# A six-layer decoder of 16 sequences: TensorE products split over two column tiles, attention in halves of eight heads, and a new order of work on every engine

### What is the reference?

```python
L, H, D, FF = 6, 16, 64, 512
def _ln(x, g, b): return (x - mean(x)) / sqrt(var(x) + eps) * g + b
def _mha(s, t, kv_w, q_w, o_w, o_b, mask):
    k, v = split(s @ kv_w, 2); q = t @ q_w           # 16 heads of 64
    scores = einsum('bhqd,bhkd->bhqk', q, k) * D ** -0.5
    attn = softmax(where(mask == 0, -1e9, scores), axis=-1)
    return einsum('bhqk,bhkd->bhqd', attn, v).reshape(b, s, H * D) @ o_w + o_b
def step(t, p):                                       # scanned over six layers
    tn = _ln(t, norm_g, norm_b); t = _mha(tn, tn, skv, sq, sow, sob, tgt_mask) + t
    tn = _ln(t, norm_g, norm_b); t = _mha(src, tn, ckv, cq, cow, cob, src_mask) + t
    tn = _ln(t, pg, pb);         t = t + (relu(tn @ w1 + b1) @ w2 + b2)
    return t, None
```

### Which lines change?

- Every full-array product of the decoder (query, key, value, both output projections, feed-forward up and down) is issued as two matmuls of 64 stationary columns each, by the new helper `halves`. The turns of the normalised rows, before a TensorE transpose, become matmuls against the identity, also through `halves`. Scores keep their form.
- Scores, reciprocals, block turns, moves and outputs go by halves of eight heads instead of groups of four; masks, exponentials and the multiplication by the reciprocal stay at four. PSUM copies of the outputs are 512 wide instead of 256.
- The normalisation's subtract and multiply, before one VectorE instruction, become two GpSimd instructions.
- The self-attention turn goes to the bank of the cross-attention outputs. Every list of work is new; the self-attention projections are now done for item n+2, and a turn's span of items is n+2 to n-3.

```diff
+HH = H // 2
-        blocks = [buf(f"blocks{i}", [S, BLK, GM * GH, 32]) for i in range(MOVES)]    # MOVES 4, GM 1
+        blocks = [buf(f"blocks{i}", [S, BLK, HH, 32]) for i in range(2)]
...
+                    def halves(out, stationary, moving, start=True, stop=True):
+                        for e in range(2):
+                            cols = slice(e * D, (e + 1) * D)
+                            last = nc.tensor.matmul(out[cols], stationary[:, cols], moving, start=start, stop=stop)
+                        return last
...
-                        last = nc.tensor.transpose(bank[:, 0:S], st.z[:, :], ident[:, :])
+                        last = halves(bank[:, 0:S], st.z[:, :], ident[:, :])
...
-                            last = nc.tensor.matmul(out[:, j * S:(j + 1) * S], weights[:, c * 128:(c + 1) * 128], rhs,
-                                                    start=True, stop=True)
+                            last = halves(out[:, j * S:(j + 1) * S], weights[:, c * 128:(c + 1) * 128], rhs)
...
-                        nc.tensor.matmul(pj[i][:, :], tn_rows, wv[:, i * 512:(i + 1) * 512],
-                                         start=True, stop=True).then_inc(v_done[i], 1)
+                        halves(pj[i][:, :], tn_rows, wv[:, i * 512:(i + 1) * 512]).then_inc(v_done[i], 1)
...
-                        for j in range(2):
-                            p = 2 * g + j
+                        for j in range(HH // 2):
+                            p = HH // 2 * i + j
...
-                            last = nc.tensor.matmul(cpv_b[e * D:(e + 1) * D, 0:2 * S], ctx_vals[:, :],
-                                                    pairs[:, e], start=True, stop=True)
+                            last = nc.tensor.matmul(cpv_b[e * D:(e + 1) * D, :], ctx_vals[:, :], pairs[:, e], start=True, stop=True)
...
-                            last = nc.tensor.matmul(bank[:, 0:E], oT[:, p, :], wo[:, p, :], start=(p == 0), stop=(p == NP - 1))
+                            last = halves(bank[:, 0:E], oT[:, p, :], wo[:, p, :], start=(p == 0), stop=(p == NP - 1))
...
-                        nc.vector.tensor_scalar(st.z[:, :], rows_of(k), st.mv[:, 0:1], st.rstd[:, 0:1],
-                                                ALU.subtract, ALU.mult).then_inc(st.z_done, 1)
+                        nc.gpsimd.tensor_tensor(st.z[:, :], rows_of(n + k), st.mv[:, 0:1].to_broadcast([S, E]), ALU.subtract).then_inc(st.centred, 1)
...
+                        nc.gpsimd.tensor_tensor(st.z[:, :], st.z[:, :], st.rstd[:, 0:1].to_broadcast([S, E]), ALU.mult).then_inc(st.z_done, 1)
...
-                        nc.vector.transpose(blocks[g // GM][:, :, g % GM * GH:(g % GM + 1) * GH, :],
-                                            probs[g % 2][:, :, :, :].rearrange("q h j c -> q j h c")).then_inc(ready[g], 1)
+                        nc.vector.transpose(blocks[i][:, :, :, :], probs[i][:, :, :, :].rearrange("q h j c -> q j h c")).then_inc(ready[i], 1)
```

More of the change, by code:

```diff
@@ L752, in group_sems, with half_sems @@
             return [sem(f"{name}{g}") for g in range(NG)]
+        def half_sems(name):
+            return [sem(f"{name}{i}") for i in range(2)]
         class Norm:
@@ L762, in __init__ @@
                 self.ve_done, self.rstd_done = sem(f"{name}_ve_done"), sem(f"{name}_rstd_done")
+                self.centred = sem(f"{name}_centred")
                 self.z_done, self.turned = sem(f"{name}_z_done"), sem(f"{name}_z_turned")
@@ L823, in decoder @@
-        cpv_users = (("ca_outputs1", coT_ready[1], -3),
-                    ("ca_outputs2", coT_ready[2], -3),
-                    ("ca_outputs3", coT_ready[3], -3),
-                    ("ff_turn", ff.tnT_ready, -3),
[L827 to L833, removed]
-                    ("up", hid_ready, -3),
[L835 to L841, removed]
+        s_users = ((0, masked_done[1], 2),
+                    (1, masked_done[3], 2))
@@ new lines, in decoder @@
+        cs_users = ((1, cmasked_done[3], -1),
+                    (0, cmasked_done[1], 0))
+        pv_users = (("sa_outputs0", oT_ready[0], 1),
+                    ("sa_outputs1", oT_ready[1], 1))
+        cpv_users = (("sa_turn", sa.tnT_ready, 2),
+                    ("ca_turn", ca.tnT_ready, 0),
+                    ("ca_outputs0", coT_ready[0], -2),
+                    ("ff_turn", ff.tnT_ready, -3),
+                    ("ca_outputs1", coT_ready[1], -2))
+        pj_users = ((("sa_project", sa_out, 0),
+                    ("query0", q_ready[0], 2),
+                    ("key0", k_ready[0], 2),
+                    ("ca_query0", cq_ready[0], 0),
+                    ("up", hid_ready, -3),
+                    ("value0", v_ready[0], 2)),
+                    (("ca_project", ca_out, -3),
+                    ("query1", q_ready[1], 2),
+                    ("key1", k_ready[1], 2),
+                    ("ca_query1", cq_ready[1], 0),
+                    ("down", ff_out, -3),
+                    ("value1", v_ready[1], 2)))
@@ L1014, in body @@
[L1014 to L1025, removed]
@@ L1034, in body @@
-                    next_layer(load_so, w_so, -1)
-                    next_layer(load_co, w_co, -3)
[L1036 to L1040, removed]
+                    arrived(w_q[0], 1)
+                    arrived(w_q[1], 1)
+                    arrived(w_k[0], 1)
+                    arrived(w_k[1], 1)
+                    arrived(w_cob, -3)
@@ new lines, in body @@
+                    arrived(w_b2, -4)
+                    next_layer(load_v, w_v[0], 1, 0)
+                    next_layer(load_v, w_v[1], 1, 1)
+                    next_layer(load_up, w_up, -4)
+                    next_layer(load_b1, w_b1, -4)
+                    next_layer(load_down, w_down, -4)
+                    if live(n, 1):
+                        sa_move(0, 1)
+                    arrived(w_sob, 0)
+                    arrived(w_cq[0], -1)
+                    arrived(w_cq[1], -1)
@@ L1061, in body @@
-                    arrived(w_b2, -3)
+                    arrived(w_v[0], 1)
+                    arrived(w_v[1], 1)
+                    arrived(w_up, -4)
+                    arrived(w_b1, -4)
+                    arrived(w_down, -4)
+                    next_layer(load_q, w_q[0], 2, 0)
+                    next_layer(load_q, w_q[1], 2, 1)
+                    next_layer(load_k, w_k[0], 2, 0)
+                    next_layer(load_k, w_k[1], 2, 1)
+                    next_layer(load_cob, w_cob, -2)
@@ L1063, in ints @@
+                    next_layer(load_b2, w_b2, -3)
+                    if live(n, 1):
+                        sa_move(1, 1)
+                    arrived(w_so, 0)
+                    arrived(w_co, -3)
                 def ints(lo, hi):
@@ L1103, in turn @@
                         free(users, name)
[L1104 removed]
+                        last = halves(bank[:, 0:S], st.z[:, :], ident[:, :])
                         if st is sa:
[L1106 removed]
+                            last = halves(bank[:, S:2 * S], st.z[:, :], ident_blocks[:, :, :].rearrange("p j c -> p (j c)"))
                         last.then_inc(st.turned, 1)
                     def sa_turn(k):
[L1110 removed]
+                        turn(sa, k, cpv_b, cpv_users, "sa_turn")
                     def ca_turn(k):
@@ L1174, in sa_outputs, with sa_scores @@
-                    def sa_outputs(g, k):
-                        wait(pe, pT_in[g // GM], moved[k])
-                        need(v_ready[g // 2], k)
-                        free(pv_users, f"sa_outputs{g}")
-                        for j in range(GH):
-                            h, e = g * GH + j, j % 2
+                        last.then_inc(done[i], 1)
+                    def sa_scores(i, k):
+                        need(q_ready[i], k)
+                        need(k_ready[i], k)
+                        free(s_users, i)
+                        scores(s_b, i, lambda rows, p: kT[rows, p, :], qT, S, sc_done)
@@ new lines, in ca_scores, with sa_outputs @@
+                    def ca_scores(i, k):
+                        need(cq_ready[i], k)
+                        need(keys_set, k)
+                        free(cs_users, i)
+                        scores(cs_b, i, lambda rows, p: keys_now[rows, :], cqT, SC, csc_done)
+                    def sa_outputs(i, k):
+                        wait(pe, pT_in[i], moved[k])
+                        need(v_ready[i], k)
+                        free(pv_users, f"sa_outputs{i}")
+                        for j in range(HH):
+                            h, e = i * HH + j, j % 2
@@ L1181, in sa_outputs @@
                             last = nc.tensor.matmul(pv_b[e * D:(e + 1) * D, (j // 2) * S:(j // 2 + 1) * S],
-                                                    v[:, h * D:(h + 1) * D], pT[g // GM][:, :, g % GM * GH + j, :], start=True, stop=True)
-                        last.then_inc(pv_done[g], 1)
-                    def ca_outputs(g, k):
-                        wait(pe, cpT_in[g // GM], moved[k])
```

(188 more changed lines are left out.)

329 lines of the change are left out of this document (96 added, 233 removed).

### What did one profiled run look like?

How to read it: one execution, slowest core, us unless ns; L and a number is a source line. 1 busy time by engine, 2 the same in 40 slices (tenths; PEclk the granted TensorE clock), 3 DMA queues, 4 the chain that set the end, 5 groups by cost and what they waited for, 6 DMA issues and landing times. The chain is left out here.

```text
span 2434.5 us, 80834 instructions
## 1 busy us (share of the span) xinstructions
PE 2364.2 (97%) x21424; PEld 1895.9 (78%) x21424; DVE 1856.4 (76%) x9690; ACT 1892.5 (78%) x7833; POOL 1238.5 (51%) x2059
## 2 busy tenths in 40 slices
PE   7699999999999999999999999999999999999977
PEld 5568788787787887877878878778788787787866
DVE  3568778878887788788877887888878878888754
ACT  2278888888888888888888888888888888888852
POOL 1345555555555555555555555555555555555531
PEclk9899999999999999999999999999999999999987
DMA  7633333444333444333444333444333444333320
GB/s 164 142 76 94 91 89 91 117 121 99 89 91 91 115 119 101 91 91 89 116 111 107 91 91 91 115 111 109 91 89 91 111 114 110 89 91 91 91 66 27
DMA packets 500763, 241.37 MB, mean 99 GB/s; under 512 B 69628, under 2 KB 492644, under 8 KB 500708
## 3 DMA queue, kind: packets, MB, share of 16 engines
q1 hardware_dynamic: 500628, 240.28, 40.0%
q10 hardware_dynamic: 80, 0.49, 0.1%
HBM read 31.89 MB, written 1.05 MB: 14 GB/s over the span
## 5 line engine op out<-in xcount | busy, mean ns | idle before, releaser
L1483 POOL TENSOR_TENSOR L_probs<-L_probs,L_part 128x512 f32<-128x512 f32 x384 | 400.0, 1042 | 549.0 <-DVE L_part L1625 549.0
L1365 ACT ACTIVATE L_probs<-L_masked,L_least 128x128 f32<-128x128 f32 x1536 | 595.0, 394 | 3.2 <-DVE L_least L1605 3.2
L1365 ACT ACTIVATE L_c_probs<-L_c_masked,L_c_least 128x120 f32<-128x120 f32 x1536 | 583.8, 386 | 0.7 <-DVE L_c_least L1605 0.7
L1483 POOL TENSOR_TENSOR L_c_probs<-L_c_probs,L_c_part 128x480 f32<-128x480 f32 x384 | 381.7, 994 | 221.7 <-DVE L_c_part L1629 221.7
L1605 DVE CUSTOM_DVE_ANT_0 L_masked<-bank,L_sa_mask_now 128x128 f32<-128x128 f32 x1536 | 354.4, 287 | 160.3 <-PE bank L1157 155.3
L1605 DVE CUSTOM_DVE_ANT_0 L_c_masked<-bank,L_ca_mask_now 128x120 f32<-128x120 f32 x1536 | 337.0, 274 | 0.0
L1365 ACT ACTIVATION_READ_ACCUMULATOR L_probs<-L_masked,L_least 128x1 f32 x1536 | 296.5, 193 | 0.0
L1365 ACT ACTIVATION_READ_ACCUMULATOR L_c_probs<-L_c_masked,L_c_least 128x1 f32 x1536 | 294.5, 192 | 0.0
L1634 DVE STREAM_TRANSPOSE L_blocks<-L_probs 128x512 f32<-128x512 f32 x384 | 266.5, 694 | 26.9 <-issue 21.3
L1634 DVE STREAM_TRANSPOSE L_c_blocks<-L_c_probs 128x512 f32<-128x512 f32 x384 | 268.3, 699 | 2.2 <-POOL L_c_probs L1483 2.2
L1157 PE MATMUL bank<-L_keys_now,L_cqT 64*128 64x120 f32 x3072 | 262.8, 290 | 1.2 <-issue 1.1
(11 more groups left out here) (164 smaller groups left out, 4496.0 us busy)
## 6 DMA issues: line engine op xcount, KB each, us to landing
L_pT<-L_blocks SPq DMA_DIRECT2D x1536, 64.0 KB, 2.2
L_c_pT<-L_c_blocks SPq DMA_DIRECT2D x1536, 64.0 KB, 2.2
comb_q<-in_caqT SPq DMA_DIRECT2D x6, 512.0 KB, 4.8
comb_o<-in_L_xattn_ca_ow SPq DMA_DIRECT2D x6, 512.0 KB, 5.9
L_cq<-L_cq_all SPq DMA_DIRECT2D x12, 256.0 KB, 2.4
L_sa_wo<-in_L_xattn_sa_ow SPq DMA_DIRECT2D x6, 512.0 KB, 3.9
L_co<-L_co_all SPq DMA_DIRECT2D x6, 512.0 KB, 3.2
L_w<-in_L_xattn_ff_w SPq DMA_DIRECT2D x12, 256.0 KB, 2.8
```

The source lines that it names most:

```text
L1365: last = nc.scalar.activation(probs[g % 2][:, j, :, 0:w], masked[g % 2][:, j, :].rearrange("q (b c) -> q b c", b=BLK), ACT.Exp, bias=least ...
L1483: nc.gpsimd.tensor_tensor(these, these, over, ALU.mult).then_inc(ready[g], 1)
```

### How fast was the old version?

| what | value |
|---|---|
| time, median of 3 runs (lowest, highest) | 2437.86 us (2437.0, 2438.96) |
| profiled execution, its span | 2437.27 us, 2434.5 us |
| TensorE matmul busy | 2364.2 us, 97% of the span, 21424 instructions |
| TensorE weight loads busy | 1895.9 us, 78% |
| VectorE, ScalarE, GpSimd busy | 1856.4 us (76%), 1892.5 us (78%), 1238.5 us (51%) |
| mean granted TensorE clock | 0.984 of full speed |
| mean length of one matmul record: attention outputs, key product, query product | 286 ns, 277 ns, 289 ns |

### What was predicted before the run?

TensorE was taken to bound the kernel, busy 230 of 230 us. Terms of about 1.6 us a turn over some 92 full turns gave 147 us, less about 25: 2315 us, between 2235 and 2405 in 8 cases of 10.

### Faster or slower?

The kernel now needs 7.9% less time.

The changed kernel takes 2246.72 us (2242.8 to 2250.94, four runs) against 2438.41 us before: a ratio of 0.9212, 95% interval 0.9192 to 0.9232, 191.7 us less. The profiled execution took 2246.69 us, with a span of 2244.9 us.

What follows compares the result with a forecast made beforehand.

Steps and rivals of the forecast that it cites:

- The path that it named to the slower side: Mask-to-move chain with two halves in flight: TensorE waits over 2 us a turn, kernel about 2475 us; slower: chance 0.11.
- The sum per turn: All savings and costs in one turn of the loop together: about 1.6 us less of 23.2.
- 0.214 us per pair of half-column matmuls: Inside the existing paired output runs: 0.054 us per record, against 0.249 or 0.224 per full-array matmul.
- 0.06 us at the end of a run: What is left at the end of a paired half-column run, some 0.06 us.
- Query, key and feed-forward: Six query and key runs and the feed-forward: about 0.08 us saved each, 0.7 together per turn.
- the turns of the rows: Turns of the normalised rows become real products and cost 0.3 us more per turn.
- projections and values: Projection and value products in a turn: 0.25 us saved.
- the scores: Eight score runs of a turn become four: 0.25 us saved.
- The term of the outputs: Eight attention output runs of a turn become four: 0.7 us saved.
- The 25 us taken off for filling, draining and handovers: Whole loop: about 25 us less gain, as self-attention starts an item earlier and ScalarE is near 18.5 of 21.6 us.

### Why was the prediction right, and what it missed?

The prediction said faster, 2315 us with a range of 2235 to 2405, because TensorE bounds the loop and its work for an item gets shorter. The measured 2246.7 us is in the range, 12 us above its lower end, and the mechanism and the direction hold, but the gain was forecast as 122 us and came out as 192. Both errors of size point the same way.

**What made the kernel faster.** TensorE, which never waits in the steady stretch, does the same products in less time: they were split over two column tiles of the array, and attention was merged from eight runs into four. The turn of the loop fell from 23.17 to 21.15 us, with TensorE busy in all of 230 us of that stretch before and after. With the changed kernel's tiling undone the turn was 22.37 us and the kernel took 2361.8 us; with the tiling alone added to the kernel before the turn was 22.0 us and the kernel took 2354.5 us. So tiling is worth 1.2 us a turn, and the halves of eight heads with their new orders 0.8 us, in either order of adding them. In whole times tiling alone gave 83 us, the rest alone 76 us, and both 192: 33 us appear only together.

**The 33 us that belong to neither part.** With tiling alone, most turns took 22.0 us, but those around the five layer ends were longer, 25 us in all, of which TensorE waited 20 for moved probabilities: 32 DMAs a turn at 0.62 us each fill 20 us of the issuing queue, and the next layer's weights come on top. The halves of eight heads also halve the number of these DMAs, and the turns of the changed kernel are 21.15 us at the layer ends too. With its moves split into 32 DMAs again, and nothing else changed, it took 2322.0 us, 75 more. Over the profiled loops alone the tiling saved 83.7 us, the rest 79.3 and both 189.0, so 26.0 us appear only together, and the 25 us at the layer ends nearly cover them. What is left of the 33 us is within the 9 us by which single executions of one kernel differ. The prediction did not look at the issuing queue at all. Its forecast did not need it, since the change halves the DMAs, but it is the reason why the two parts are worth more together than apart. The path that it named to the slower side, a chain of masks, exponentials and moves that holds TensorE up, did not come about: no such wait showed in the steady stretch.

**The sum per turn, 1.6 us forecast against 2.02 measured.** It took 0.214 us per pair of half-column matmuls and 0.06 us at the end of a run from the existing output runs. A query or key run then had to take about 0.92 us; they take 0.87 to 0.98. Query, key and feed-forward were to save 0.7 and saved 0.68; the turns of the rows were to cost 0.3 and cost 0.36. The other terms were too small: projections and values saved 0.40 where 0.25 was said, the scores 0.40 for 0.25, and the outputs 0.90 for 0.7.

The term of the outputs was also put down to the wrong cause. The prediction had them saved by merging eight runs into four. With the merging and the new orders alone they took 4.08 us a turn for 4.38, only 0.30 less; with the tiling of the other products alone, and the outputs as they were (on column tiles already), they took 3.73 us, 0.65 less. The missing idea is the border. Before, an output run was followed by a whole product or by scores in six of eight places and took 0.53 to 0.59 us there, against 0.49 where another output run followed. With every product but the scores on column tiles, the border remains only around three blocks of scores. The run without tiling shows the same on a product that it does not touch: the cross outputs took 1.01 us between whole products and 0.86 us between tiled ones. The scores go with the merging and its orders and not with the tiling: they took 4.15 us with the merging, tiled or not, and 4.54 us with the tiling alone.

**The 25 us taken off for filling, draining and handovers.** This step was too large. The part ahead of the loop's first turn grew by 6.7 us and the part behind the last shrank by 7.3; the first six turns of the loop, in which the pipeline fills, took 109.9 us for 116.8, 5 us less of a gain than six steady turns bring; and the steady turns have no wait. The 20 us that did not come about and the 0.4 us a turn above, 39 us over 92 turns, are most of the 70 us between forecast and result. ScalarE at 204 of 230 us and VectorE at 189 of 230 did not hold TensorE up.

**Centring on GpSimd.** The prediction gave it no part, rightly: back on VectorE the kernel took 2242.0 us with the same turn of 21.15 us.

**Left open.** Halves of eight heads and the new orders were not tried apart, since the lists of work and the bank users belong together. Without tiling the two together save 0.4 us a turn in the scores, 0.3 in the outputs and 0.1 in all the rest. That most of this is the smaller number of runs is likely, since it lies in the merged products, but it is not shown apart.

### What carries over to other kernels?

If a float32 kernel is bound by TensorE, try to split full-array products into two matmuls of 64 stationary columns and issue them alternating; one tile after the other made a run half as long again (1.46 us for 0.97). Convert what stands between them too, even short transposes: a change of the array's shape cost about 0.1 us here, half of what a pair of half-column matmuls takes, and with whole transposes between tiled runs the kernel took 10 us more. When pricing such a change, look at the neighbours of a run and not only at the run itself. And before a loop gets shorter, count what one issuing queue has to start in a turn: with 32 DMAs at 0.62 us the queue, and not TensorE, set the pace at the layer ends.

### What did the runs show of the hardware?

- Two float32 matmuls of 64 columns side by side, 128 moving columns each, take 0.205 us a pair inside a run: 16 records in 1.04 us, the last 0.273. A whole 128x128 product took 0.224 to 0.249 us in the kernel before.
- A change between column tiles and the scores' row tiles costs about 0.1 us: the same key run took 0.87 and 0.98 us, depending on what follows; an output run took 0.59 us between whole products and 0.44 us between tiled ones.
- Matmuls on a free tile start ahead of older ones on a busy tile: in the run with the tiles one after the other, a key record starts at 1204.63 and a query record at 1204.73, though all query matmuls stand ahead of the key matmuls in the program. In TensorE: Matmul & The Clock Gate, under Part 3: Packing small matmuls, the Trainium skill says that matmuls start and end strictly in program order; this trace differs for the starts, and the measurement decides.
- A DMA of moved probabilities costs the issuing queue about 0.62 us whether it carries 64 KB or 128 KB; four took 2.49 us in both kernels.
